# Three phases of a two-layer network in one block, with their ends and beginnings interleaved

### What does this kernel compute?

```python
def _layernorm(x, axis=-1, eps=1e-05):
    m = jnp.mean(x, axis=axis, keepdims=True)
    v = jnp.var(x, axis=axis, keepdims=True)
    return (x - m) / jnp.sqrt(v + eps)

x = _layernorm(x + _L0_attn_ref(x, ...))   # selective scan (Mamba)
x = _layernorm(x + _L0_ffn_ref(x, ...))    # feed-forward part, FP4-quantized
x = _layernorm(x + _L1_attn_ref(x, ...))   # differential attention
x = _layernorm(x + _L1_ffn_ref(x, ...))    # last part

# feed-forward: x, h and the weights quantized and dequantized in blocks of 16, hidden size 352
h = silu(fp4_linear(x, w_gate)) * fp4_linear(x, w_up)
y = fp4_linear(h, w_down)

# attention: 16 maps (8 heads, 2 of 8 dimensions each)
q, k = rope(x @ Wq.T), rope(x @ Wk.T)
o = softmax(q1 k1^T) v - lam * softmax(q2 k2^T) v
o = o * rsqrt(mean(o^2) + eps) * ln_w + ln_b
y = (o * (1 - LAMBDA_INIT)) @ Wo.T

# last part: weights of +1 and -1, 128 (twice) -> 512 -> 512 -> 128
h = relu(s0 * ([x, -x] @ w0)) * 2
h = relu(s1 * (h @ w1)) * 2
y = s2 * (h @ w2)
```

### What was edited?

The three blocks become one, so that each engine has one program that calls the steps of the parts in a written order. On-chip tiles that used to be freed with a block are now cut from two regions (`early`, `late`) that are used twice, the last part's hidden splits lie in attention's q and k tiles, and the eight PSUM banks are named once and shared. Semaphore waits are added where a step of one part overwrites or reads what another left. Steps and their operations are otherwise those of before; most of the diff is indentation. Its core:

```diff
+class Arena:
+    def __init__(self, tile):
+        self.words = tile.rearrange("p a b -> p (a b)") if len(tile.shape) == 3 else tile
+        self.at = 0
+
+    def take(self, name, shape, dt=F32):
+        n = math.prod(shape[1:])
+        words = n if dt == F32 else n // 2
+        t = self.words[0:shape[0], self.at:self.at + words]
+        self.at += words
...
+    def rewind(self):
+        self.at = 0
...
 # feed-forward part
-        STEPS = range(-1, GROUPS + 3)
-        block = ctx.enter_context(nc.Block())
-            dve.wait_ge(norm_chain, GROUPS)
+    gp, up, th = k.bank[0:2], k.bank[2:4], k.bank[4:6]
+    dn = k.bank[6][:].rearrange("p (a b) -> p a b", a=GT)
+    sc = k.bank[7]
...
 # attention
-            for n in range(-5, FIRST):
-                body(n, n % RING)
-            with eng.Fori(0, (LAST + 1 - FIRST) // RING) as i:
-                for d in range(RING):
-                    body(RING * i + d + FIRST, (d + FIRST) % RING)
-            for n in range(LAST + 1, BATCH + 3):
-                body(n, n % RING)
+    ma, mb = k.bank[0:2]
+    s1 = [t[:].rearrange("p (a b) -> p a b", a=2) for t in k.bank[2:4]]
+    s2 = [t[:].rearrange("p (a b) -> p a b", a=2) for t in k.bank[4:6]]
+    pv = [t[:].rearrange("p (a b) -> p a b", a=2) for t in k.bank[6:8]]
+            pool.wait_ge(f.norm_chain, m // 2 + 1 if isinstance(m, int) else GROUPS)
+        pe.wait_ge(f.silu_ready, GT * GROUPS)
+                if isinstance(m, int) and m == 0:
+                    pe.wait_ge(f.hid_ready, GT * GROUPS)
+                    if isinstance(n, int) and n == 0 and u == 0:
+                        pe.wait_ge(f.norm_chain, GROUPS)
+                        pe.wait_ge(f.h_back, GROUPS)
...
 # last part
+    H1, H2 = (Split(n, FC, 2, 2, Arena(t[:].rearrange("p r m t -> p (r m t)").bitcast(F32)).take)
+              for n, t in (("h1", k.qs), ("h2", k.ks)))
+    tp, gp = k.bank[2], k.bank[3:5]
+    hp = [*k.bank[5:8], k.bank[1]]
+    op = k.bank[0][:].rearrange("p (a b) -> p a b", a=GT)
+                dve.wait_ge(att.norm_chain, 2 * (n + 3) if isinstance(n, int) and n < 2 else BATCH)
+        pe.wait_ge(att.max_ready, 2 * HEADS * BATCH)
+                if isinstance(m, int) and m == 0 and f == 1:
+                    pe.wait_ge(att.exp_ready, 2 * HEADS * BATCH)
+                if isinstance(n, int) and n == 0:
+                    pe.wait_ge(att.left, 4 * BATCH)
+                    pe.wait_ge(att.oT_ready, BATCH - 1)
+            if isinstance(m, int) and m == 0:
+                pe.wait_ge(att.r_ready, BATCH)
...
 # build
+        def parts(eng, ffn_part, attention_part, mlp_part):
+
+            ffn = ffn_part(eng)
+            for n in range(-1, 8):
+                ffn(n)
+            attention = attention_part(eng)
+            attention(-5, -5 % ATT_RING)
+            for n in range(-4, -1):
+                attention(n, n % ATT_RING)
+                ffn(n + 12)
+            for n in range(-1, 3):
+                attention(n, n % ATT_RING)
+            with eng.Fori(0, 2) as i:
+                for d in range(ATT_RING):
+                    attention(ATT_RING * i + d + 3, (d + 3) % ATT_RING)
+            for n in range(11, 15):
+                attention(n, n % ATT_RING)
+            mlp = mlp_part(eng)
+
+            order = (15, -2, 16, -1, 17, 0, 18, 1)
+            for n in order:
+                if n < 2:
+                    mlp(n, n % 2)
+                else:
+                    attention(n, n % ATT_RING)
+            with eng.Fori(0, (GROUPS - 4) // 2) as i:
+                mlp(2 * i + 2, 0)
+                mlp(2 * i + 3, 1)
+            for n in range(GROUPS - 2, GROUPS + 2):
+                mlp(n, n % 2)
```

More of the change, by code:

```diff
@@ L1023, in attention_phase, with sem @@
-def attention_phase(nc, k):
+    f = Ctx()
+    sb = k.late.take
+    def sem(name):
+        return k.ctx.enter_context(nc.semaphore("f_" + name))
+    qw, qx = k.qw, k.qx
+    wgT = sb("wgT", [P, HID])
+    wuT = sb("wuT", [P, HID])
+    wdT = sb("wdT", [P, len(HC), DM])
+    xqT = sb("xqT", [P, 2, GTOK])
+    sg = sb("sg", [P, GT, HID])
+    hid = sb("hid", [P, GT, HID])
+    hxs = sb("hxs", [P, NHB, QB])
+    hmagic = sb("hmagic", [P, NHB, QB])
+    hq = sb("hq", [P, NHB, QB])
+    hout = sb("hout", [P, 2, NHB, QB])
@@ new lines, in ffn_phase @@
+    hqT = sb("hqT", [P, 2, len(HC), P])
+    stats = sb("stats", [P, GT, 6])
+    mv = sb("mv", [P, GT, 2])
+    spare = sb("spare", [P, 1])
+    eps = sb("eps", [P, GT])
+    minus = sb("minus", [P, GT])
+    veps = sb("veps", [P, GT])
+    nmean = sb("nmean", [P, GT])
+    rstd = sb("rstd", [P, GT])
+    shift = sb("shift", [P, GT])
+    gp, up, th = k.bank[0:2], k.bank[2:4], k.bank[4:6]
+    dn = k.bank[6][:].rearrange("p (a b) -> p a b", a=GT)
+    sc = k.bank[7]
+    h_scale = [sc[:, NHB * i:NHB * i + NHB] for i in range(2)]
@@ new lines, in ffn_phase @@
+    h_inv = sc[:, 2 * NHB:3 * NHB]
+    x_scale = sc[:, 3 * NHB:3 * NHB + NXB]
+    x_inv = sc[:, 3 * NHB + NXB:3 * NHB + 2 * NXB]
+    w_turned = sem("w_turned")
+    w_copied = sem("w_copied")
+    x_step = sem("x_step")
+    x_abs = sem("x_abs")
+    x_magic = sem("x_magic")
+    x_add = sem("x_add")
+    x_sub = sem("x_sub")
+    x_back = sem("x_back")
+    x_turned = sem("x_turned")
+    x_copied = sem("x_copied")
+    up_ready = sem("up_ready")
+    silu_ready = sem("silu_ready")
+    hid_ready = sem("hid_ready")
@@ new lines, in ffn_phase, with has, sync @@
+    h_step = sem("h_step")
+    h_abs = sem("h_abs")
+    h_magic = sem("h_magic")
+    h_add = sem("h_add")
+    h_sub = sem("h_sub")
+    h_back = sem("h_back")
+    h_turned = sem("h_turned")
+    h_copied = sem("h_copied")
+    down_ready = sem("down_ready")
+    stat_chain = sem("stat_chain")
+    const_ready = sem("const_ready")
+    rstd_step = sem("rstd_step")
+    shift_ready = sem("shift_ready")
+    norm_chain = sem("norm_chain")
+    def has(m):
+        return 0 <= m < GROUPS
+    def sync(sp):
+        sp.dma_start(k.identb[:], k.identb_dram).then_inc(k.identb_loaded, 16)
+        sp.dma_start(k.aprm[:], k.aprm_dram).then_inc(k.aprm_loaded, 16)
+        sp.dma_start(k.kb[:], k.kbits_dram).then_inc(k.kbits_loaded, 16)
+        sp.dma_start(k.scl[:], k.scl_dram).then_inc(k.kbits_loaded, 16)
+        zeros, ones = (k.fill_dram[i:i + 1].unsqueeze(1) for i in range(2))
+        n, w = MAX_ROW - STACK, 2 * HEADS * SEQ
+        k.const_loads = 0
+        for dst, src in [(t[STACK:MAX_ROW], zeros.broadcast_to([n, ATT_RING, w])) for t in (k.qs, k.ks)] + [
+                (k.ks[MAX_ROW:MAX_ROW + 3], ones.broadcast_to([3, ATT_RING, w]))]:
+            sp.dma_start(dst.rearrange("p r m t -> p r (m t)"), src).then_inc(k.const_loaded, 16)
+            k.const_loads += 1
+        for slot in range(ATT_RING):
+            sp.dma_start(k.vx[:, slot].rearrange("p t h c -> p t (h c)"),
+                         k.vrow_dram.unsqueeze(1).broadcast_to([P, SEQ // P, HEADS * 32])).then_inc(k.const_loaded, 16)
+            k.const_loads += 1
+        return lambda n: None
@@ new lines, in scalar, with silu, took_h, normalize @@
+    def scalar(act):
+        def silu(n, j):
+            if has(n):
+                act.wait_ge(up_ready, GT * n + j + 1)
+                wait(act, hid_ready, GT * (n - 1) + j + 1)
+                nc.scalar.activation(sg[:, j], gp[j % 2][:, 0:HID], ACT.Silu).then_inc(silu_ready, 1)
+        def took_h(m, j):
+            if has(m):
+                act.wait_ge(h_turned, GT * m + j + 1)
+                wait(act, down_ready, GT * m + j - 1)
+                src = th[j % 2][:, 0:len(HC) * P].rearrange("p (c t) -> p c t", c=len(HC))
+                nc.scalar.activation(hqT[:, j % 2, 0:full], src[:, 0:full], ACT.Copy)
+                rows = HC[-1][1]
+                nc.scalar.activation(hqT[0:rows, j % 2, full], src[0:rows, full], ACT.Copy).then_inc(h_copied, 1)
+        def normalize(m):
+            act.wait_ge(shift_ready, m + 1)
+            for j in range(GT):
+                last = nc.scalar.activation(k.x_all[:, GT * m + j, :], dn[:, j], ACT.Identity,
+                                            scale=rstd[:, j:j + 1], bias=shift[:, j:j + 1])
+            last.then_inc(norm_chain, 1)
+        for n, dst in enumerate((wgT, wuT)):
+            act.wait_ge(w_turned, n + 1)
+            nc.scalar.activation(dst[:], (gp[0], up[0])[n][:, 0:HID], ACT.Copy).then_inc(w_copied, 1)
+        act.wait_ge(w_turned, 3)
+        for c, (_, rows) in enumerate(HC):
+            last = nc.scalar.activation(wdT[0:rows, c, :], th[1][0:rows, P * c:P * c + P], ACT.Copy)
+        last.then_inc(w_copied, 1)
+        def step(n):
+            silu(n, 0)
+            m = n - 1
+            if has(m):
+                act.wait_ge(h_step, 5 * m + 5)
+                wait(act, h_sub, m)
+                nc.scalar.activation(hmagic[:], hxs[:], ACT.Abs).then_inc(h_abs, 1)
+            silu(n, 1)
+            took_h(n - 2, 0)
+            took_h(n - 2, 1)
+            if has(n - 3):
```

(360 more changed lines are left out.)

1596 lines of the change are left out of this document (570 added, 1026 removed).

### What did one profiled run look like?

How to read it: one execution, slowest core, us unless ns; L and a number is a source line. 1 busy time by engine, 2 the same in 40 slices (tenths; PEclk the granted TensorE clock), 3 DMA queues, 4 the chain that set the end, 5 groups by cost and what they waited for, 6 DMA issues and landing times. The chain is left out here.

```text
span 1171.4 us, 15467 instructions
## 1 busy us (share of the span) xinstructions
PE 938.8 (80%) x4332; PEld 470.9 (40%) x4347; DVE 940.0 (80%) x1597; ACT 720.2 (61%) x1406; POOL 824.9 (70%) x771
## 2 busy tenths in 40 slices
PE   5698888888897987657786458899999998399996
PEld 2233333333333332234554324454555543145553
DVE  3699999999999999968765136798889883379996
ACT  2776776767776766344443224777777767387772
POOL 1899989898989899636555355577778733467773
PEclk9899999999999999978886756999999999699998
DMA  5651616161625250060000032332332310000001
GB/s 163 261 218 72 232 58 253 39 252 43 247 82 208 90 200 36 0 125 5 0 1 1 0 108 70 97 110 74 92 109 69 97 57 2 0 1 10 18 16 30
DMA packets 34877, 103.84 MB, mean 89 GB/s; under 512 B 3627, under 2 KB 22443, under 8 KB 23979
## 3 DMA queue, kind: packets, MB, share of 16 engines
q1 hardware_dynamic: 34807, 103.03, 25.5%
HBM read 93.71 MB, written 8.91 MB: 88 GB/s over the span
## 5 line engine op out<-in xcount | busy, mean ns | idle before, releaser
L554 PE MATMUL m_yac<-m_hC,ident 128*128 128x512 f32 x512 | 261.1, 629 | 76.2 <-DVE m_hC L315 47.6
L506 POOL TENSOR_TENSOR m_dBu<-m_du,m_Bt 128x1024 f32<-128x1024 f32 x128 | 299.3, 2355 | 6.5 <-DVE m_dA L306 5.1
L306 DVE TENSOR_TENSOR_SCAN m_dA<-m_dA,m_dBu 128x512 f32<-128x512 f32 x184 | 221.4, 1217 | 15.0 <-ACT m_dA L444 12.1
L1217 DVE TENSOR_REDUCE a_nm<-a_s 128x2 f32<-128x512 f32 x256 | 168.7, 683 | 65.2 <-PE a_s L1458 64.2
L1406 ACT ACTIVATE a_pT<-a_s 128x512 f32<-128x512 f32 x256 | 151.4, 602 | 77.1 <-PE a_s L1458 76.0
L554 PEld LDWEIGHTS m_yac<-m_hC,ident 128*128 128x128 f32 x512 | 91.5, 195 | 224.5 <-issue 107.4
L444 ACT ACTIVATE m_dA<-m_delta,mprm 128x510 f32<-128x510 f32 x256 | 169.2, 674 | 0.3
L1458 PE MATMUL a_s<-ks,qs 72*128 72x256 bf16 x512 | 104.1, 288 | 24.7 <-DVE a_nm L1217 14.4
L315 DVE TENSOR_TENSOR m_hC<-m_dA,m_Ct 128x512 f32<-128x512 f32 x184 | 122.7, 667 | 0.0
L516 POOL TENSOR_TENSOR m_hC<-m_hS,m_Ct 128x512 f32<-128x512 f32 x72 | 94.6, 1314 | 31.8 <-DVE m_hS L306 31.5
L1752 POOL TENSOR_TENSOR b_h_rest<-b_h_full,b_h_parts 128x512 f32<-128x512 f32 x64 | 77.2, 1212 | 44.2 <-ACT b_h_parts L1777 36.1
(11 more groups left out here) (228 smaller groups left out, 1764.1 us busy)
## 6 DMA issues: line engine op xcount, KB each, us to landing
m_Bt<-bcd SPq DMA_DIRECT2D x32, 1024.0 KB, 6.2
m_Ct<-bcd SPq DMA_DIRECT2D x32, 1024.0 KB, 6.6
qs<-parts SPq DMA_DIRECT2D x16, 576.0 KB
ks<-parts SPq DMA_DIRECT2D x48, 192.0 KB
parts<-a_part SPq DMA_DIRECT2D x32, 192.0 KB, 2.2
out<-x_all SPq DMA_DIRECT2D x8, 256.0 KB, 2.3
mprm<-in_mprm SPq DMA_DIRECT2D x1, 1203.0 KB, 7.0
vx<-in_vrow SPq DMA_DIRECT2D x4, 256.0 KB
```

The lines of the kernel that those rows point to most:

```text
L306: nc.vector.tensor_tensor_scan(out, decay, dBu[:, g % RD], 0.0, ALU.mult, ALU.add).then_inc(scan_ready, 1)
L506: nc.gpsimd.tensor_tensor(dBu[:, g % RD:g % RD + CH], du[:, n % 2], Bt[:, s].unsqueeze(1).broadcast_to([P, CH, GTOK]), ALU.mult).then_inc( ...
L554: return nc.tensor.matmul(out, lhsT, rhs, start=start, stop=stop)
L1217: nc.vector.tensor_reduce(nm[:, slot % 2, q, 2 * pair:2 * pair + 2], s1[i % 2][:], AX.X, ALU.max, negate=True).then_inc(max_ready, 1)
```

### How fast was the old version?

| what | before |
|---|---|
| time, median of 3 | 1174.78 us |
| the profiled execution's own time | 1173.17 us |
| its span on the core | 1171.4 us |
| TensorE busy | 938.8 us (80%) |
| VectorE busy | 940.0 us (80%) |
| ScalarE busy | 720.2 us (61%) |
| GpSimd busy | 824.9 us (70%) |

### Did it help?

Run time went down by 1.7%.

The time is 1154.63 us (median of four runs), 19.9 us less than 1174.55 us of the kernel before in the same runs: ratio 0.9834, 95% interval 0.9813 to 0.9855.

The account below looks back on a forecast made before the run. No engine was taken to set the pace at the seams, only drain and fill chains of short dependent steps. 1174.8 - 18 (first seam) - 9 (second) = 1148, a microsecond or so kept back: 1149 us, between 1137 and 1161.

Parts of the forecast that it names:

- The first seam: Feed-forward part into attention: first row-maximum scores at 672 instead of 690.4, about 18 us earlier.
- attention's fill: First seam: q and k split, way through DRAM, to first row-maximum scores; 28.8 us, its chain staying whole.
- VectorE's statistics: First seam: VectorE first finishes an earlier group's statistics, delaying attention's fill about 3 us.
- GpSimd's quantization: First seam: quantizing the last hidden group stands ahead of attention's first split, estimated at 8 us with its small operations.
- The second seam: Attention into last part: last exponential to second layer takes 28 us instead of 37.4, a gain of about 9 us.
- the two chains hold each other up: Second seam: last batch's steps and last part's splits take turns; second layer also waits for the last output projection.
- The bulk: All three parts away from the seams: instructions kept, so no term for it in the sum.
- The way to the other side: Both seams: in-order engines make drain waits fill waits, nothing overlaps, some chains lengthen; about 1178 us; chance of slower 0.04.

### Why was the prediction right in its outcome, and where its sum was off?

**The outcome.** 1149 us was forecast, between 1137 and 1161; it is 1154.63, faster by 19.9 us instead of 25.6. The cause is the one that was named: at both seams (feed-forward part into attention, attention into the last part) one part's drain and the next one's fill were chains of short dependent steps, one behind the other, and the change lets them run side by side. Taking the interleaving out at both seams and keeping all the rest of the change gave 1170.45 us, 15.8 of the 19.9 back. Taking it out at the first seam alone cost 10.3 us, at the second alone 6.4; the sum, 16.7, is within a microsecond of the two together, closer than the 2 to 3 us to which each time is known. The remaining 4.1 us come from the single block. Its trace shows 4.5 us at the second seam: the last part's first weights are made ahead of time, and its first input no longer waits for attention's last normalization and the meeting of all engines.

**The first seam: the term that was mis-sized, 18 us forecast, 10.1 measured.** The sum let attention's fill (28.8 us) start when the feed-forward part has scaled its last hidden group, and charged it 3 us for VectorE's statistics and 8 for GpSimd's quantization of that group ahead of the first split of q and k. That put attention's first row-maximum scores (the first maxima) 41.6 us after the start of this last scaling; they came after 47.0. What it missed is a second crossing of the two parts on GpSimd: the four small operations of a feed-forward normalization (1.6 us together) were written behind attention's rotation (5.0 and 5.7 us). The write-back of a group waited for them, the next group's residual matmul waited for the write-back because there is one accumulator for all groups, and attention's transposes and first maxima stood behind that matmul on TensorE. TensorE idled 8.5 and 9.5 us so. With only these small operations moved ahead of the rotation, the two waits fell to 3.2 and 4.1 us, about what they are in the kernel before, the first maxima came 37.4 us after the last scaling, and the kernel took 1143.73 us, 10.9 us less than with the change as made. So the order of a few short instructions was worth as much as the whole overlap of this seam had brought. In the trace of the change, statistics ready at 660.5 were not used before 669.5, when the rotation was done. The Trainium skill, in PSUM — Partial Sum Buffer, Engine vs sequencer instructions, calls the queues of ScalarE, VectorE and GpSimd "strict FIFO" and says that matmuls start in program order; this trace agrees.

That the first maxima were missed by only some 5.5 us is in part luck. GpSimd's 8 us were there (649.0 to 656.9, small operations included), but the split did not wait for them: GpSimd stood idle for 3.8 us until attention's transposes came through TensorE behind the first delayed residual. By that other path the split was done 12.3 us later than the fill alone would have had it, where the sum had 11; with the small operations moved it was 6.9. The other 4.3 us of the miss stood between the split and the first maxima, behind the second delayed residual.

**A give-back that the sum did not have.** From first maxima to first exponential the change takes 27.4 us instead of 24.5, which ate 2.9 of the 13.0 us won up to the first maxima. The second batch's transposes stand at 679.45, behind the same feed-forward step, so its split is sent to DRAM later against the first maxima: 4.2 us after them (680.10), before the change 1.4 us (690.39). Before:

```profile
691.74 0.90 SPq L1171 DMA_DIRECT2D parts<-a_part  x2
```

After:

```profile
684.32 0.90 SPq L1190 DMA_DIRECT2D parts<-a_part  x2
...
696.80 1.04 PE L1474 MATMUL bank<-ks,qs 72*128 72x256 bf16 x4 [4.33 <-DMA ks<-parts]
```

The second batch's maxima then start 16.7 us behind the first instead of 13.8, the same 2.9 us. With GpSimd's small operations moved it is 15.5, and the first exponential comes after 26.2.

**The second seam: 9 us forecast, 10.9 measured.** From the end of attention's last exponential to the last part's second layer 28 us were forecast instead of 37.4; it was 26.5 (27.1 from the exponential's start). With the steps of the two parts written one after the other in the single block, 6.4 of the 10.9 us were lost and 4.5 stayed; the forecast made no such division. Its view that the two chains hold each other up held: attention's last head normalization could have run at 993.1, when GpSimd had made its factor, and ran at 1003.67, behind the last part's splits on VectorE. The timeline of the kernel after:

```profile
990.23 2.91 POOL L1402 TENSOR_TENSOR a_rms<-a_ms_eps,neg_half 128x16 f32<-128x16 f32 x1
...
1001.69 2.06 DVE L1711 TENSOR_TENSOR qs<-qs 128x512 bf16<-128x512 f32 x2 [0.60 <-ACT qs L1794]
...
1003.67 0.42 DVE L1282 TENSOR_TENSOR late<-late,a_rms 128x256 f32<-128x256 f32 x1
...
1004.15 0.69 PE L1573 MATMUL bank<-ident,late 128*128 128x128 f32 x2 [8.16 <-DVE late L1282]
```

TensorE waited 8.2 us for it. What an order that lets it pass would give was not tried.

**The bulk, held to be unchanged.** Feed-forward bulk, attention's bulk and the last part differ by 0.2, 0.8 and 0.6 us. The scan, whose instructions are the same, ended 2.5 us later in the trace after. In four more kernels with the same scan and the same places of its tiles it ended 0.7 to 2.2 us later than in the one trace of before. So this end varies by 1.8 us among traces with the same scan; whether the tiles' new places cost the rest stays open.

**The way to the other side**, that the waits of one part become waits of the other until nothing is gained (about 1178 us), was real as a mechanism and wrong as a sum: the first seam gave 7.9 us less than the forecast 18, and moving four small operations on one engine brought back all of that and 3 us more.

### What carries over to other kernels?

Where two pipelines meet, their drain and fill are chains of short steps, and writing them in turn into one program per engine won back part of the shorter chain: 10.1 us of 28.8 at the first seam as written, 20.9 with the better order on GpSimd, and 10.9 of 16.6 at the second, of which 4.5 came with the single block alone. Here each seam could be sized by itself, and the gains added. Then walk every engine's queue at the seam and look for a short operation on the older part's chain behind a long one of the younger part: here 1.6 us of work, twice behind 5 to 6 us of rotation, cost 10.9 us. The list of waits in the seam names it: an idle engine, the write that it waits for, and, one step back, a small operation whose inputs had long been there.

### What did the runs show of the hardware that was not expected?

The same four maxima matmuls took 1.03 us before and 0.60 us after. Before, TensorE came out of 4.7 us of waiting for a transfer; after, they follow straight on the feed-forward part's matmuls. Stretches of the kernel after (length; busy us of TensorE, its weight loads, VectorE, ScalarE and GpSimd; granted clock; DMA share; GB/s):

```profile
675.00:680.00 5.00, 5.00 (x35) 4.83 (x35) 0.30 (x2) 1.09 (x4) 0.00 (x0) 0.77 0.01 3
680.00:685.00 5.00, 3.52 (x20) 1.71 (x19) 4.47 (x15) 2.75 (x6) 3.01 (x5) 1.00 0.00 0
690.00:695.00 5.00, 2.40 (x10) 1.74 (x10) 1.98 (x3) 2.75 (x7) 2.33 (x6) 0.50 0.56 152
```

The clock was granted in full (2.4 GHz) in the stretch of the first maxima, behind five microseconds in which TensorE was busy throughout (0.77 there). In the next stretch, 685 to 690 us, TensorE ran in short bursts between VectorE's maxima, 3.66 us busy, and the granted clock was 0.75; from 690 to 695 us it was at half (1.2 GHz), 2.40 us busy. In the kernel before it was 0.50 from 690 to 695 us, where the first maxima run behind the wait for the transfer. The interleaving thus also lets a part of attention's fill run at the higher clock. How much of the time gained is due to that was not measured.
